# Moving vector work of a fused attention and feed-forward kernel: subtractions, norms and weight differences change engines, and the chains get a slot longer

**Profile.** One profiled execution on the slowest core, in us unless ns is written; L12 is line 12 of the kernel. 1 busy time (PEld: TensorE's weight loads), 2 busy tenths in 40 slices (PEclk: granted clock), 3 DMA queues, 4 the chain that ended last, 5 costly groups with the idle time before them and its releaser, 6 DMA issues.

```text
span 378.2 us, 6549 instructions
## 1 busy us (share of the span) xinstructions
PE 252.5 (67%) x2048; PEld 176.9 (47%) x2064; DVE 347.0 (92%) x1620; ACT 225.6 (60%) x359; POOL 34.8 (9%) x29
## 2 busy tenths in 40 slices
PE   0553525746258697587676776897868786677996
PEld 0221213433135565365444664665546554555874
DVE  5489999999999999999999999999999999995642
ACT  1387778766377767654766763858468665621320
POOL 8125630000100000002000000000000000000000
PEclk9986556555558998878998996889669986988999
DMA  7610034543363544442343435451535155526000
GB/s 190 237 25 0 14 71 65 104 85 70 65 76 63 83 79 71 84 100 42 49 93 70 91 57 87 89 109 35 94 69 111 22 91 96 107 43 127 0 29 28
DMA packets 93155, 28.55 MB, mean 75 GB/s; under 512 B 85888, under 2 KB 92608, under 8 KB 93120
## 3 DMA queue, kind: packets, MB, share of 16 engines
q1 hardware_dynamic: 92096, 27.87, 37.8%
q10 hardware_dynamic: 1024, 0.27, 0.3%
HBM read 4.00 MB, written 2.10 MB: 16 GB/s over the span
## 4 chain that ended last, share of the span: by engine, by line
DVE 86%; PE 9%; DMA 2%; ACT 1%; issue 1%; POOL 1%; DVEq 0%
DVE folded_sum L554 16%; DVE probs L545 15%; DVE probs L567 15%; DVE top L539 6%; DVE fold_b L534 5%; DVE fold_c L537 4%; PE ps_f L755 4%; DVE hid L581 4%; DVE gated L575 3%; PE ps_y L768 3%; DVE xn L453 3%; DVE stats L424 3%; DVE fold_a L528 3%; DVE rtotal L560 2%; DVE fold_a L530 1%; DMA probsT<-probs 1%
## 5 line engine op out<-in xcount | busy, mean ns | idle before, releaser
L365 ACT CAST probs<-ps_s 128x512 bf16<-128x512 f32 (+1 forms) x176 | 86.1, 556 | 59.4 <-PE ps_s L726 47.1
L369 ACT ACTIVATE probs<-probs 128x512 bf16<-128x512 bf16 (+1 forms) x64 | 81.9, 1280 | 30.1 <-DVE probs L545 30.1
L723 PE MATMUL ps_s<-k_alone,q_dense 128*128 128x128 bf16 (+3 forms) x250 | 71.7, 368 | 30.4 <-ACT probs L365 29.7
L567 DVE TENSOR_SCALAR probs<-probs,rtotal 128x128 bf16<-128x128 bf16 (+3 forms) x256 | 69.4, 313 | 0.1
L554 DVE SCALAR_TENSOR_TENSOR folded_sum<-probs 128x64 bf16<-128x64 bf16 (+3 forms) x256 | 67.2, 315 | 0.0
L545 DVE TENSOR_SCALAR probs<-probs,top 128x128 bf16<-128x128 bf16 (+3 forms) x256 | 62.8, 306 | 0.1
L755 PE MATMUL ps_f<-x1T,wg 128*128 128x256 bf16 (+1 forms) x288 | 45.4, 301 | 26.1 <-DVE hid L581 25.7
L768 PE MATMUL ps_y<-wd_i,hid 128*128 128x256 f32 (+1 forms) x192 | 57.4, 428 | 0.0
L723 PEld LDWEIGHTS ps_s<-k_alone,q_dense 128*128 128x128 bf16 x256 | 28.0, 115 | 60.4 <-ACT probs L365 42.4
L740 PE MATMUL ps_o<-v_all,probsT 128*128 128x16 bf16 x640 | 26.8, 173 | 36.2 <-DMA probsT<-probs 36.2
L726 PE MATMUL ps_s<-mask,ident 128*128 128x128 bf16 x192 | 48.2, 259 | 1.1 <-issue 1.1
(11 more groups left out here) (84 smaller groups left out, 290.7 us busy)
## 6 DMA issues: line engine op xcount, KB each, us to landing
out<-y_out SPq DMA_DIRECT2D x8, 256.0 KB, 2.8
k_alone<-k_dense SPq DMA_DIRECT2D x64, 16.0 KB, 1.8
probsT<-probs SPq DMA_TRANSPOSE x64, 3.7
x_sb<-in_x SPq DMA_DIRECT2D x1, 768.0 KB, 8.3
wg_i<-in_wq_gate SPq DMA_DIRECT2D x1, 704.0 KB, 8.4
wu_i<-in_wq_up SPq DMA_DIRECT2D x1, 704.0 KB, 8.3
wd_i<-in_wq_down SPq DMA_DIRECT2D x1, 640.0 KB, 9.1
wqkv<-in_w_qkv SPq DMA_DIRECT2D x1, 384.0 KB, 5.7
```

The costliest lines, as they stand in the source:

```text
L365: nc.scalar.copy(unit_cols(m)[:, w * i:w * (i + 1)], ps_s[:, k % RING, 0:w]).then_inc(scores_out, 1)
L369: nc.scalar.activation(unit_cols(m), unit_cols(m), ACT.Exp, scale=SCALE).then_inc(exp_done, 1)
L567: done = nc.vector.tensor_scalar(v, v, rtotal[:, m % U, h:h + 1], None, ALU.mult)
L723: done = nc.tensor.matmul(bank[:, w * j:w * (j + 1)], q_dense[:, b % 2, h // 8, P * qt:P * qt + P], k_alone[:, b % 2, h, 0:w], start=(qt > ...
```

**Timings so far.**

| | before |
|---|---|
| time, median of 3 (lowest to highest) | 380.24 us (379.84 to 382.84) |
| profiled execution: its time, its span | 380.05 us, 378.2 us |
| VectorE (DVE) busy | 347.0 us, 92% of the span |
| TensorE (PE) busy, weight loads beside it | 252.5 us, 176.9 us |
| ScalarE (ACT) busy | 225.6 us, 60% |
| GpSimd (POOL) busy | 34.8 us, 9% |
| chain that ended last, share of the span | DVE 86%, PE 9%, DMA 2% |
| longest waits of DVE | 12.7 us for the tanh, 4.5 us for the K copy, 3.9 us for the first load of x |
| one small DVE operation (`veps`, 128x4) | 166 ns |
| mean granted TensorE clock | 0.808 |

**Task.**

```python
# x: (4, 512, 256) bf16; H = 16 heads of 16; HID = 704
def _layernorm(x, axis=-1, eps=1e-05):
    m = jnp.mean(x, axis=axis, keepdims=True)
    v = jnp.var(x, axis=axis, keepdims=True)
    return (x - m) / jnp.sqrt(v + eps)

def attn(x, W_qkv, b_qkv, W_out, b_out):          # bf16
    qkv = x @ W_qkv + b_qkv                        # split in q, k, v; 16 heads each
    coef = jnp.einsum('bhqd,bhkd->bhqk', q_h, k_h) / scale
    coef = jnp.where(causal[None, None], coef, -jnp.inf)
    attn = jax.nn.softmax(coef, axis=-1)
    att = jnp.einsum('bhqk,bhkd->bhqd', attn, v_h) # heads put side by side
    return att @ W_out + b_out

def _qlinear(x, wq, scale):                        # f32
    W = (wq.astype(jnp.float32) - 128.0) * scale[:, None]
    return jnp.einsum('bsd,hd->bsh', x, W)

x = x + attn(_layernorm(x), ...)
n = _layernorm(x)
gate = jax.nn.silu(_qlinear(n, wq_gate, s_gate))
x = x + _qlinear(gate * _qlinear(n, wq_up, s_up), wq_down, s_down)
```

**Change tried.**

- The subtraction of the row maximum for the 16 units of 128 keys goes from DVE to ACT: an activation with the negated maximum as bias, one for each head, just before the exponential. The reduction of these units writes the negated maximum.
- Centring and scaling of the first norm of sequences 1 to 3 and of the second norm of halves 0 to 6 go from DVE to ACT (26 of 32 tiles of 128x256). DVE makes a negated mean for each of the 12 norms. The norm of sequence 0 and of the last half stays on DVE.
- The four subtractions that split the feed-forward weights, the scaling of the down weights, and the zeroing of the second half of `k_alone` go from GpSimd to DVE.
- The product with V comes one slot later (lag 8 for 7) and, within a slot, behind the feed-forward matmuls. What follows on a half comes two slots later, and the program has two more slots. The loads of `k_alone` are spread over four slots, two heads in each.
- The copy of scores waits for the transposing DMA of the unit eight before, where it waited for that unit's product with V.

```diff
-    LAG_MAX, LAG_EXP, LAG_SUM, LAG_PV = 2, 3, 5, 7
-    LAST = N + LAG_PV + 17
+    LAG_MAX, LAG_EXP, LAG_SUM, LAG_PV = 2, 3, 5, 8
+    LAST = N + LAG_PV + 18
...
-    QKV_SLOT = {"XT": 2, "K0": 4, "Q0": 5, "K1": 6, "Q1": 9, "V0": 10, "V1": 12}
+    QKV_SLOT = {"XT": 3, "K0": 4, "Q0": 6, "K1": 7, "Q1": 8, "V0": 11, "V1": 12}
     NORM1_SLOT = 0
-    HALF_SLOT = {"heads_out": LAG_PV + 7, "OT": LAG_PV + 8, "W": LAG_PV + 9, "res": LAG_PV + 10, "FT": LAG_PV + 12,
-                 "gate": LAG_PV + 13, "down": LAG_PV + 16, "y": LAG_PV + 23}
+    HALF_SLOT = {"heads_out": LAG_PV + 8, "OT": LAG_PV + 9, "W": LAG_PV + 10, "res": LAG_PV + 11, "FT": LAG_PV + 13,
+                 "gate": LAG_PV + 14, "down": LAG_PV + 17, "y": LAG_PV + 24}
+    KEYS_SLOT = {0: QKV_SLOT["K0"] + 2, 1: QKV_SLOT["K1"] + 3}
...
# GpSimd: gone from here
-            def rests(part):
-                for j, (rest, w) in enumerate(((wg_f, wg), (wu_f, wu))):
-                    pool.wait_ge(w_whole, 2 * (part + 1) + j + 1)
-                    pool.tensor_tensor(rest, rest, w[:, part, :, :], ALU.subtract).then_inc(w_rest, 1)
...
# ScalarE
-                    act.wait_ge(unit_done, m + 1 - 2 * PAIRS)
+                    act.wait_ge(in_probsT[(m - 2 * PAIRS) % XQ], 16 * ((m - 2 * PAIRS) // XQ + 1))
...
             def exponentials(m):
-                act.wait_ge(diff_ready, m + 1)
+                if unit(m)[3] == 0:
+                    subtract_max(m)
+                    act.wait_ge(small_diff_ready, small0[m + 1])
+                else:
+                    act.wait_ge(diff_ready, m + 1 - small0[m + 1])
                 nc.scalar.activation(unit_cols(m), unit_cols(m), ACT.Exp, scale=SCALE).then_inc(exp_done, 1)
+
+            def norm_centre(sems, k, tiles, t0, b0, which):
+                act.wait_ge(sems["eps"], 2 * (k + 1))
+                for t in range(tiles):
+                    nc.scalar.activation(centred[:, which, t, :], x_sb[:, b0(t), :], ACT.Identity,
+                                         bias=minus_mean[:, t0 + t:t0 + t + 1]).then_inc(sems["centred"], 1)
+
+            def norm_scale(sems, k, tiles, t0, b0, which):
+                act.wait_ge(sems["centred"], tiles * (k + 1))
+                act.wait_ge(sems["recip"], k + 1)
+                for t in range(tiles):
+                    fold = 1 if which else FOLD
+                    nc.scalar.activation(xn[:, b0(t), :].rearrange("p (r a) -> p r a", r=fold),
+                                         centred[:, which, t, :].rearrange("p (a r) -> p r a", r=fold), ACT.Copy,
+                                         scale=rdev[:, t0 + t:t0 + t + 1]).then_inc(sems["done"], 1)
+
+            def subtract_max(m):
+
+                act.wait_ge(top_done, m + 1)
+                for h in range(GH):
+                    v = unit_heads(m)[:, h, :]
+                    done = nc.scalar.activation(v, v, ACT.Identity, bias=minus_top[:, m % U, h:h + 1])
+                done.then_inc(small_diff_ready, 1)
...
# ScalarE, the loop of slots
                 if n < N:
                     scores_to_sbuf(n)
+                if half_at(n, "heads_out"):
+                    heads_out(half_at(n, "heads_out")[0])
+                if b < B - 1 and r == NORM1_SLOT + 2:
+                    first_norm(b + 1, norm_scale)
+                if half_at(n, "FT") and half_at(n, "FT")[0] < C - 1:
+                    second_norm(half_at(n, "FT")[0], norm_scale)
                 for name, at in mix_at(n):
                     mix_out(name, at)
                 if half_at(n - 1, "gate", HT):
                     gate_tanh(*half_at(n - 1, "gate", HT))
                 if 0 <= n - LAG_EXP < N:
                     exponentials(n - LAG_EXP)
-                if half_at(n, "heads_out"):
-                    heads_out(half_at(n, "heads_out")[0])
+                if b < B - 1 and r == NORM1_SLOT + 1:
+                    first_norm(b + 1, norm_centre)
+                if half_at(n + 1, "FT") and half_at(n + 1, "FT")[0] < C - 1:
+                    second_norm(half_at(n + 1, "FT")[0], norm_centre)
                 whole_weights(n)
...
# VectorE
+                nc.vector.tensor_scalar(minus_mean[:, t0:t0 + tiles], mean_r[:, t0:t0 + tiles], -1.0, None,
+                                        ALU.mult).then_inc(sems["eps"], 1)
...
-                nc.vector.tensor_reduce(top[:, m % U, :], E, AX.X, ALU.max).then_inc(top_done, 1)
+                    if qt == 0:
+                        nc.vector.tensor_reduce(minus_top[:, m % U, :], E, AX.X, ALU.max, negate=True).then_inc(top_done, 1)
+                    else:
+                        nc.vector.tensor_reduce(top[:, m % U, :], E, AX.X, ALU.max).then_inc(top_done, 1)
...
+            def rests(part):
+
+                for j, (rest, w) in enumerate(((wg_f, wg), (wu_f, wu))):
+                    dve.wait_ge(w_whole, 2 * (part + 1) + j + 1)
+                    nc.vector.tensor_tensor(rest, rest, w[:, part, :, :], ALU.subtract).then_inc(w_rest, 1)
+
+            def scale_down():
+                dve.wait_ge(wd_whole, 2)
+                nc.vector.tensor_tensor(wd[:, 0:HT - 1, :], wd[:, 0:HT - 1, :],
+                                        sdown[:, :].unsqueeze(1).to_broadcast([P, HT - 1, D]), ALU.mult).then_inc(wd_ready, 1)
+                nc.vector.tensor_tensor(wd[0:HP[-1], HT - 1, :], wd[0:HP[-1], HT - 1, :], sdown[0:HP[-1], :],
+                                        ALU.mult).then_inc(wd_ready, 1)
...
             for phase in range(6):
                 first_norm(0, phase)
+            nc.vector.memset(k_alone[:, 1, :, :].rearrange("p h s -> p (h s)").bitcast(f32), 0.0).then_inc(zeroed, 1)
...
+                if n in (3, 6):
+                    rests((n - 3) // 3)
+                if n == 9:
+                    scale_down()
...
-                if has_new:
+                if has_new and unit(new)[3] > 0:
                     subtract_max(new)
...
# TensorE, the loop of slots
-                if 0 <= n - LAG_PV < N:
-                    head_products(n - LAG_PV)
                 if half_at(n, "gate", HT):
                     gate_up(*half_at(n, "gate", HT))
                 if half_at(n, "down", HT):
                     down(*half_at(n, "down", HT))
+                if 0 <= n - LAG_PV < N:
+                    head_products(n - LAG_PV)
```

More of the change, by code:

```diff
@@ L63, in width @@
         return P * (unit(m)[3] + 1)
+    small0 = [sum(unit(k)[3] == 0 for k in range(m)) for m in range(N + 1)]
     bank0 = [0]
@@ L121, in preln_attention_ffn @@
         mean_r = sb("mean_r", [P, NT], bf16)
+        minus_mean = sb("minus_mean", [P, NT], f32)
+        minus_top = sb("minus_top", [P, U, GH], f32)
         var_r = sb("var_r", [P, NT], bf16)
@@ L186, in preln_attention_ffn @@
         diff_ready = sem("diff_ready")
+        small_diff_ready = sem("small_diff_ready")
         exp_done = sem("exp_done")
@@ L236, in _, with load_keys @@
         def _(sp):
-            def load_keys(b, t):
+            def load_keys(b, t, first, heads):
                 sp.wait_ge(qk_ready, 4 * b + 2 * t + 1)
-                for h in range(8 * t, 8 * t + 8):
+                for h in range(8 * t + first, 8 * t + first + heads):
                     r = HD * (h - 8 * t)
@@ L268, in _ @@
             sp.wait_ge(zeroed, 1)
-            load_keys(0, 0)
-            load_keys(0, 1)
+            load_keys(0, 0, 0, 8)
+            load_keys(0, 1, 0, 8)
             for n in range(LAST):
@@ L273, in _ @@
                 if b < B - 1:
[L274 to L278, removed]
+                    for t in range(2):
+                        k = r - KEYS_SLOT[t]
+                        if 0 <= k < 4:
+                            if t == 0 and k == 0:
+                                sp.wait_ge(zeroed, 2)
+                            load_keys(b + 1, t, 2 * k, 2)
                 if 0 <= n - LAG_SUM < N:
@@ L288, in deviation @@
             def deviation(n_sems, k, tiles, t0):
-                pool.wait_ge(n_sems["eps"], k + 1)
+                pool.wait_ge(n_sems["eps"], 2 * k + 1)
                 pool.tensor_tensor(dev[:, t0:t0 + tiles], veps[:, t0:t0 + tiles], half[:, 0:tiles],
                                    ALU.pow).then_inc(n_sems["dev"], 1)
-            def rests(part):
-                for j, (rest, w) in enumerate(((wg_f, wg), (wu_f, wu))):
-                    pool.wait_ge(w_whole, 2 * (part + 1) + j + 1)
-                    pool.tensor_tensor(rest, rest, w[:, part, :, :], ALU.subtract).then_inc(w_rest, 1)
[L298 to L304, removed]
             pool.memset(half[:, :], 0.5).then_inc(blank, 1)
@@ L315, in _ @@
             deviation(n1, 0, QT, 0)
-            pool.memset(k_alone[:, 1, :, :].rearrange("p h s -> p (h s)").bitcast(f32), 0.0).then_inc(zeroed, 1)
             for n in range(LAST):
@@ L323, in _ @@
                     deviation(n2, c, HQ, B * QT + HQ * c)
[L324 to L329, removed]
         @block.scalar
@@ L367, in exponentials, with first_norm, second_norm @@
```

(39 more changed lines are left out.)

**After the run.** New time over old: 0.9619, so faster.

| | before | after |
|---|---|---|
| time, median of 4 (lowest to highest) | 380.52 us (379.84 to 382.84) | 366.62 us (365.08 to 367.39) |
| ratio, 95% interval | | 0.9619 (0.9567 to 0.9671) |
| span of the profiled execution | 378.2 us | 363.3 us |
| DVE busy, idle | 347.0, 31.2 us | 320.7, 42.6 us |
| ACT busy | 225.6 us | 265.8 us |

The kernel is faster by 13.9 us, 3.8%. DVE has 26.3 us less work, and waits 11.4 us more.

What follows compares the result with a forecast made beforehand. The prediction took DVE to bound the kernel where the change acts: 380.2 us, less 31.1 us leaving DVE, plus 11 us coming to it and 3 us of waits, gives 363 us; likeliest 362 us, range 354 to 370 us (8 in 10).

Steps and rivals of the forecast that it cites:

- the bound: DVE sets the time where the change acts: busy 59.8 of 60 us at 90-150 us, always at 200-250 us.
- subtraction and norms off DVE, negated means on it: 128-key subtractions (14.9 us), norm centring (5.9 us) and scaling (10.3 us) leave DVE; twelve negated means add 2 us.
- weight work and zeroing onto DVE: Added DVE work: four weight differences 6.4 us, scaling of down weights about 2 us, zeroing 0.5 us.
- new waits of DVE: Allowance of 3 us because ACT, in order and tied to DVE by weight splitting, would not fit every slot.
- the small subtractions: Row-maximum subtractions of the 128-key units, counted as 14.9 us leaving DVE.
- Wrong step 1: Weight differences moved from GpSimd cost DVE 1.6 us each, 6.4 us in all, and down-weight scaling about 2 us.
- Wrong step 2: ACT, with 46 us more and 271 us in all, fits under DVE's 327 us; new waits only 3 us.
- The prediction's way to the other side: Late ACT costs 3 us in each of 8 halves, differences cost GpSimd's time: 385 us; slower by over 1%: 0.02.
- the chains: Longer lags were given nothing, since the slot distance between steps of the last half is unchanged.
- The prediction's tail: The kernel's end, waiting in turn for PE, ACT and DVE, was expected to stay as it was.

**Why the range held, and why two steps of the prediction were wrong.**

The prediction took DVE for the bound, moved 31.1 us off it and 11 us onto it, allowed 3 us of new waits, and came to 362 us in a range of 354 to 370 us. The kernel took 366.6 us, for 380.5 us before. The range held partly by luck, because three errors of size nearly cancelled. In DVE's busy and idle time of the profiled executions:

| term | sum | measured |
|---|---|---|
| subtraction and norms off DVE, negated means on it | -29.1 us | -21.0 us |
| weight work and zeroing onto DVE | +9 us | -5.3 us |
| new waits of DVE | +3 us | +11.4 us |
| together | -17 us | -14.9 us |

The second row is DVE's busy time in the kernel with the weight work, the zeroing and the longer chains alone (341.7 us), less the 347.0 us of before; the first is the rest of the way to 320.7 us.

**The main cause of the gain** is that GpSimd's weight work and zeroing no longer hold DVE up. Each kernel in this table is beside the one above it:

| kernel | ratio | worth |
|---|---|---|
| before | 1 | |
| weight differences and scaling from GpSimd to DVE, alone | 0.9873 | -4.8 us |
| the zeroing from GpSimd to DVE and longer chains as well | 0.9783 | -3.4 us |
| the subtraction of the 128-key units on ACT as well | 0.9533 | -9.5 us |
| the norms on ACT as well, which is the full change | 0.9619, and 0.9646 when run again | +3.3 to +4.3 us |

The worth is the difference of two ratios times 381 us. The first two steps are 8.3 us of the 13.9 us, and since the longer chains were worth nothing in either place where they were run for themselves, the 3.4 us are put down to the zeroing, which was not run by itself. The two moves to ACT together are worth 5.2 to 6.2 us. The subtraction without the norms would have given 9.5 us, and the norms take 3.3 to 4.3 us of that back.

**The bound was right in the middle, and the small subtractions were rightly called the best move.** With the norms kept on DVE it is busy 78.00 of 78.03 us in one long stretch. The subtraction then took DVE's busy time down by 10.2 us (341.7 to 331.5 us) and gave 9.5 us.

**Wrong step 1: GpSimd's work was taken as free.** The sum booked the weight work as 8.4 us more for DVE, by its cost there. That cost came as estimated, 1.62 us for each difference. But while GpSimd did the same work in 3 us each, DVE stood still inside its own instructions: a fold of 0.42 us took 2.96 us beside it, and two divisions 5.65 us for 0.40 us. The page of the profile shows this as busy DVE, not as a wait. Moved alone, the weight work made the kernel 4.9 us faster, where the sum had it 8.4 us slower; DVE's busy time fell by 5.7 us though it got 8.3 us of work. The zeroing did the same at the start: the scaling of the first norm took 4.35 us beside it and 1.52 us without. This also inflated two rows that the sum was built on. The subtractions of 128 keys were 14.9 us before and 11.8 us with the weight work off GpSimd, and the scaling of all norms 12.7 us before and 9.9 us with the zeroing off GpSimd as well. The 2.8 us of the scaling belong to the norm of sequence 0 alone, which stays on DVE, so 26 of 32 shares of them, 2.3 us, were booked in error; with the 3.1 us of the subtractions that is 5.4 us of the 8.1 us by which the first term was too large.

The Trainium skill, "SBUF — State Buffer", section "Who interferes with whom", says that a DVE instruction in a two-port mode, and one with two SBUF inputs while GpSimd reads SBUF, blocks for the whole of a GpSimd instruction that came first. The traces agree: the folds (two inputs) and the divisions ended 0.05 to 0.3 us after GpSimd's differences, and the scaling (one input) waited behind a zeroing that only writes, its first operation taking 3.29 us.

**Wrong step 2: new waits of 3 us, because ACT had room on average.** ACT's work grew by 40 us, to 265.8 us, and its total was estimated well (271 us). But DVE waits 11.4 us more, nearly all of it in two places. The first is the start, 3.8 us up to the point where DVE takes the reciprocal of the softmax sum of unit 4, the fifth of the 64 units of attention. From 20 to 40 us ACT was busy already 17.1 of 20 us, since it splits the weights there, and the change puts the centring and scaling of sequence 1's norm into exactly those slots. ACT is then most of the chain from 19 us to 57 us, and each of its microseconds delays the start of the steady part. With that one norm back on DVE, which gives DVE 2.2 us of work, the reciprocals of unit 0 and unit 4 came 4.6 us earlier and the kernel took 361.6 us beside 367.0 us on the same chip.

The second place is the steady part, from the reciprocal of unit 4 to that of unit 56: 6.8 us of new waits, where DVE had waited 0.3 of 249.2 us. The two moves take 15.6 us off DVE there, and the stretch gets only 8.8 us shorter. Most of these waits, 4.4 us, are for ACT's tanh, and the chain that ended last runs through ACT's centring and scaling there (2.76 us for four scalings at 168.67 us). Which instruction of ACT holds DVE up there was not settled by a run.

The prediction's way to the other side named this cause, ACT too late in its slots, but priced it at 3 us in each of 8 halves and paired it with dearer weight differences. Its own terms (24 us of waits in place of 3, and 5.8 us more for the differences) add up to about 390 us, not 385 us.

**Moves to ACT don't add up.** The subtraction is worth 9.5 us without the norms on ACT and 1.7 to 2.7 us with them, which is not clear of noise (369.6 us with it back on DVE, 366.6 and 367.0 us with the full change). The norms gain 3.5 us while the subtraction stays on DVE (ratio 0.9783 to 0.969), and cost 3.3 to 4.3 us once it is on ACT. Of that cost the norm of sequence 1 explains all: the other norms on ACT are, with it on DVE, at 0.9505 beside 0.9533 for none, intervals that overlap.

**Right for the chains in the number.** The prediction gave them nothing, because the distance in slots between the steps of the last half is unchanged. Alone they measured a ratio of 1.000 (0.998 to 1.002), and with the norms on DVE and the rest of the change in place, 0.9529 short and 0.9533 long. The prediction's tail, which was to stay, got 3.5 us longer with the chains alone, counted from the reciprocal of unit 62, but that reciprocal came 2.4 us earlier. The chains took away 36 us of TensorE's waits for transposed probabilities; of these only one, of 4.07 us at 338.49 us, stood in the chain that ended last before.

**What to carry to other kernels.**

A busy instruction can be a blocked one: compare the longest of a group with its median, and look at what GpSimd does at the time, before the group's mean goes into a sum. Work handed to an engine with free time on average must be placed by stage; here 4.2 us of one norm, put where ACT had hardly any room, cost 5.4 us, while the other norms gained nothing that is clear of noise. When two moves fill the same engine, price the second with the first in place.

**What the runs showed of the hardware that was not expected.**

- One GpSimd instruction of 3 us stretched a single DVE fold to 2.96 us and two divisions, across two such instructions, to 5.65 us. Not every DVE instruction is held: the first four `BATCH_NORM_STATS2` ran wholly beside a zeroing (2.50 to 6.01 us) and took 0.41 to 0.43 us each, as the others do (mean 412 ns).
- The difference of 1,408 f32 values took 3.05 us on GpSimd and 1.62 us on DVE, and the zeroing of 4,096 f32 values 3.51 and 3.47 us, so a zeroing costs much the same on both.
- On ACT the subtraction of a 128x128 bf16 tile has a mean of 427 ns, and on DVE 251 ns; the union of 64 of them is 20.9 us on ACT and 11.8 us on DVE, as neighbours overlap. A row's mean times its count is more than its busy time.
